# Indirect gathers and scatters issued without a bound on their indices

**Profiler page.** The page is one execution under the profiler, slowest core; times in us unless marked ns, Lnnn a source line. Parts: engine busy times, 40 slices in busy tenths (PEclk is TensorE's granted clock), DMA queues, the critical chain, the costliest instruction groups (busy, mean ns, idle before and its releaser), DMA issues. The chain is left out here.

```text
span 9038.2 us, 120240 instructions
## 1 busy us (share of the span) xinstructions
PE 6316.0 (70%) x25321; PEld 4065.1 (45%) x25321; DVE 5649.9 (63%) x15294; ACT 1204.3 (13%) x3633; POOL 5738.8 (63%) x4337
## 2 busy tenths in 40 slices
PE   3777774247777707999952899989994998554542
PEld 2677764136666503444432444444442554333331
DVE  8888887567777798887655856685301006444446
ACT  0111110034444400000013000000000003100000
POOL 0677776577777788888888566656663000577772
PEclk6555555577777755555556999999997999555555
DMA  7888883658888713444321999999984874211111
GB/s 314 288 305 311 308 297 73 172 131 229 230 231 227 218 0 62 73 72 65 53 16 1 321 318 329 328 332 321 315 264 140 302 270 186 85 50 50 50 50 33
DMA packets 1276670, 1676.31 MB, mean 185 GB/s; under 512 B 588422, under 2 KB 1072131, under 8 KB 1246693
## 3 DMA queue, kind: packets, MB, share of 16 engines
q1 hardware_dynamic: 886236, 1117.52, 38.0%
q0 software_dynamic: 338688, 205.34, 14.4%
q10 hardware_dynamic: 51600, 351.75, 9.8%
HBM read 1194.15 MB, written 480.42 MB: 185 GB/s over the span
## 5 line engine op out<-in xcount | busy, mean ns | idle before, releaser
L346 POOL DMA_INDIRECT wgt_t<-wsum,idx x832 | 1477.3, 1776 | 778.5 <-DMA wgt_t<-wsum,idx 436.6
L346 POOL DMA_INDIRECT cnt_t<-tot,idx x832 | 1510.7, 1816 | 432.1 <-issue 237.3
L342 POOL DMA_INDIRECT G<-rel_t,gi x880 | 890.4, 1012 | 1111.8 <-ACT gi L1192 844.1
L346 POOL DMA_INDIRECT rec_s<-slot,pos_i x896 | 922.9, 1030 | 503.7 <-issue 444.2
L342 POOL DMA_INDIRECT Z<-kv_t,bw x880 | 926.6, 1053 | 281.4 <-issue 271.9
L2154 PE MATMUL pS<-At,Z 128*128 128x448 f32 x2800 | 1078.5, 542 | 33.1 <-DMA At<-cnt_t 33.1
L1214 PE MATMUL pw<-oh,G 128*128 128x128 f32 x1760 | 574.0, 469 | 595.2 <-DVE oh L1230 402.9
L2154 PEld LDWEIGHTS pS<-At,Z 128*128 128x128 f32 x2800 | 524.9, 190 | 540.2 <-issue 496.8
L1214 PEld LDWEIGHTS pw<-oh,G 128*128 128x128 f32 x1760 | 416.3, 319 | 752.9 <-issue 489.8
L1926 PE MATMUL pw<-oh,Y 128*128 128x128 f32 x1760 | 697.3, 500 | 81.3 <-DVE Y L1947 81.2
L392 DVE SCALAR_TENSOR_TENSOR hit<-bk,keyC,early 128x512 bf16<-128x512 f32 x840 | 604.2, 745 | 123.1 <-DMA bk<-key_d 113.3
(11 more groups left out here) (454 smaller groups left out, 10253.5 us busy)
## 6 DMA issues: line engine op xcount, KB each, us to landing
At<-cnt_t SPq DMA_DIRECT2D x300, 1568.0 KB, 9.5
wgt_t<-zt ACTq DMA_DIRECT2D x100, 1568.0 KB
At<-wgt_t SPq DMA_DIRECT2D x100, 1568.0 KB, 8.0
cnt_t<-zt ACTq DMA_DIRECT2D x60, 1568.0 KB
cnt_t<-zt SPq DMA_DIRECT2D x40, 1568.0 KB
bk<-key_d SPq DMA_DIRECT2D x238, 256.0 KB, 3.8
Z<-q_t SPq DMA_DIRECT2D x880, 66.0 KB
u_d<-V SPq DMA_DIRECT2D x220, 256.0 KB
```

The source lines that it names most:

```text
L342: nc.gpsimd.indirect_dma_start(dst, None, table, bass.IndirectOffsetOnAxis(ap=idx.bitcast(U32), axis=0), bounds_check=bound[table.shape[0] ...
L346: nc.gpsimd.indirect_dma_start(table, bass.IndirectOffsetOnAxis(ap=idx.bitcast(U32), axis=0), src, None, bounds_check=bound[table.shape[0] ...
```

**Old kernel.**

| | before |
|---|---|
| median of 3 runs | 9035.54 us |
| profiled execution | 9040.19 us |
| its span | 9038.2 us |
| PE (matmul) busy | 6316.0 us, 70% |
| POOL (GpSimd) busy | 5738.8 us, 63% |
| DVE (VectorE) busy | 5649.9 us, 63% |
| ACT (ScalarE) busy | 1204.3 us, 13% |
| mean granted TensorE clock | 0.695 of full |
| software queue (indirect transfers) | 338,688 packets, 205.34 MB |

**Reference program.**

```python
# layer 0: attention over the edges; sums by source row
keys_j = einsum(Wk(edge_attr) * h_k[col], wkl_w) + wkl_b
ex = exp(qk - m[row]); alpha = ex / segment_sum(ex, row)[row]
aggr = segment_sum(alpha * msg(edge_attr, h_v[col]), row)
# layer 1: three rounds of a normalised neighbour sum
msg = (h @ W)[src] * norm[:, None]
h = segment_sum(msg, dst) + b
# layer 2: weighted neighbour sum
agg = segment_sum(edge_weight[:, None] * x[row], col)
# layer 3: messages by edge type
msgs = h_all[edge_type, col] * norm_w[:, None]
h = segment_sum(msgs, row)
```

**Patch.** The two helpers pass neither `bounds_check` nor `oob_is_err` to the indirect transfer. Before, a register with the last row number of the table was given along, and an index above it would have been skipped and reported as an error. The registers are still set by `set_bounds` ahead of each stage, and the indices are the same.

```diff
         def gather(dst, table, idx, s):
             nc.gpsimd.indirect_dma_start(dst, None, table, bass.IndirectOffsetOnAxis(ap=idx.bitcast(U32), axis=0),
-                                         bounds_check=bound[table.shape[0]], oob_is_err=True).then_inc(s.h, 16)
+                                         ).then_inc(s.h, 16)

         def scatter(table, idx, src, s, add=True):
             nc.gpsimd.indirect_dma_start(table, bass.IndirectOffsetOnAxis(ap=idx.bitcast(U32), axis=0), src, None,
-                                         bounds_check=bound[table.shape[0]], oob_is_err=True,
+                                         
                                          **({"compute_op": ALU.add} if add else {})).then_inc(s.h, 16)
```

**Effect.** The kernel needs nearly the same time, 0.43% less.

The kernel without bounds takes 8992.9 us at the median of 6 runs (8988.69 to 9005.24), against 9035.62 us of the kernel before in the same comparison (9021.36 to 9041.98, 6 runs). The ratio is 0.9957, with a 95% interval of 0.9944 to 0.9970: 42.7 us less.

A forecast was written before the change was run, and what follows sets the result against it. GpSimd's turn was taken to set the pace in most stages: 3000 turns x 0.04 us = 120 us off about 9035 us, giving an expected 8920 us, range 8640 to 9050; faster 0.59, same 0.28, slower 0.13.

The forecast's parts named there:

- one price for every transfer, times 3000 turns: Whole kernel: the check costs an estimated 0.04 us per transfer; some 3000 of 4320 turns are GpSimd's alone: 120 us.
- the weight chain is late there: End of the weight stage: TensorE waits 141.5 us for weight-table tiles, so GpSimd's chain is late, partly awaiting earlier scatters' landings.
- The counts: From about 3.1 ms on: counts and weights were said to run at GpSimd's turn too; no separate size.
- shorter spans reach the end nearly everywhere: Whole kernel: shorter transfers shorten the total, until PE at its low clock (691 of 910 us) or landings take over.
- The layer 3 stage: Last gather stage: GpSimd busy 890 of 1230 us for 880 gathers, 264 us of gaps, so it runs at GpSimd's turn.
- The record stage: First record stage: GpSimd busy 700 of 910 us for 680 scatters, 0.30 us gaps fill the rest, so GpSimd's turn.
- the check lies in the instruction's span: Every indirect transfer: spans hold the per-index work, so an index check would lie there; 0.30 us of issue follows each.
- The rival of a longer path without a bound: All transfers: another descriptor path adds 0.03 us each; with 3600 turns on the path about 9145 us; slower given 0.13.

The follow-up runs named there:

- the silent bound: Against the kernel before, gathers and plain scatters keep the bound but raise no error (oob_is_err off), accumulating scatters unchanged: 9050.79 us, ratio 0.9991 (0.9981 to 1.0000).

**Why the gain was forecast too large.**

The forecast was 8920 us, a gain of 115 us; the kernel took 8992.9 us, a gain of 42.7 us. The direction was right and the size was not.

**The main cause.** The gain comes from layer 3's 880 gathers. Without a bound the median one takes 945 instead of 1011 ns. In that stage GpSimd issues one gather after another and nothing else comes near its pace, so the stage shrank from 1157.2 to 1103.2 us, 54.0 us, close to 880 times the 62 ns that the mean lost. Layer 3 started 10.2 us later than before, which leaves 43.8 us of the profiled pair's span. With the bound taken from these gathers alone, the kernel gained 50.3 us (ratio 0.9947, 0.9930 to 0.9964), which within the intervals is as much as with all bounds off (ratio 0.9957, 0.9944 to 0.9970).

**The step that failed: one price for every transfer, times 3000 turns.** The prediction took 0.04 us for each indirect transfer, whatever its kind, and 3000 turns (a transfer and the gap up to the next) in which GpSimd alone sets the pace. The runs show another price for each kind of transfer, and a gain at the end of the kernel for 880 turns alone. (Record scatters write the sorted edges; accumulating scatters fill the tables of edge counts and weights.)

| transfer | x | median with bound | without | what reached the end |
|---|---|---|---|---|
| gather, layer 3 | 880 | 1011 ns | 945 ns | 54 us |
| gather, layer 0 | 880 | 1013 ns | 947 ns | none |
| record scatter | 896 | 972 ns | 960 ns | none shown (not run alone) |
| accumulating scatter | 1664 | 1553 ns | 1552 ns (its bound alone off), 1564 ns (all off) | no gain |

For gathers 0.04 us was too little (0.066), for the 2560 scatters far too much (0.012 and nothing). With the bound taken from the accumulating scatters alone the kernel took 9058.77 us against 9062.26 (ratio 0.9999, 0.9988 to 1.0010). The chains of counts and weights therefore ended no earlier, and TensorE's wait for the first weight tiles stayed at 140.5 us (141.5 before). That the weight chain is late there was read rightly; the bound had nothing to take off it. The counts were not GpSimd's turn alone: before the change TensorE waited only 14.1 us for the count table, and GpSimd, done with the counts, waited 35.6 us for VectorE ahead of the remaining weights, so time taken off the counts would first have met these waits.

**The pace of layer 0's pass.** The prediction held that shorter spans reach the end nearly everywhere, until another engine or the landings take over. In layer 0's pass something else took over at once. Before, GpSimd's gathers (926.6 us) and 880 gaps of 0.30 us filled 1191 of 1199 us there and it waited only 9.5 us for buffers, so it looked like the pace. With the bound taken from layer 0's gathers alone they got as short as layer 3's, and the kernel did not get faster (9069.27 against 9062.26 us, ratio 1.0009, 0.9999 to 1.0018): GpSimd waited 115.8 us for free buffers instead of 22.1. With a quarter of these gathers left out altogether the pass still took 1168 us, against 1201 with all of them. Two paces lay nearly on top of one another. The second isn't VectorE's load: with its counting left out the pass took 1217.5 us. TensorE's waits for record rows (169.4 us of 900) point at that landing, but this was only read, not isolated, and what sets the second pace stays open.

**What was right.** The layer 3 stage was read as GpSimd's alone, and was. The record stage was read the same way, and its last scatter does start 5.6 us earlier (1476.3 for 1481.9); but counts and weights come next on GpSimd, and layer 0 begins 3.7 us later, so none of it is shown to reach the end. That the check lies in the instruction's span and not in the issue gap was right too: the gap stayed at 0.30 us. The rival of a longer path without a bound did not come about: gathers and record scatters got shorter, and the accumulating ones did not get longer with their bound alone off.

The Trainium skill, "DMA: Bandwidth & Descriptors", section "SWDGE vs HWDGE vs iDMA", says that transfers issued from GpSimd have their descriptors computed by software on its cores. This agrees with the runs: with the same indices and bytes, two options of the call alone move the time of a gather from 1011 ns to 997 (no error report) and 945 ns (no bound).

**What stays open.** In the profiled pair layer 3 starts 10.2 us later without bounds. GpSimd takes up the remaining 672 weights at the same time in both (5018.4 before, 5018.3 us after), and its last weight scatter starts 9.2 us later (6897.3 for 6888.1). Between 5010 and 6930 us its scatters take 4.4 us more (1182.8 for 1178.4) and its waits for earlier landings 4.1 us more (439.1 for 435.0). With all bounds off the median accumulating scatter is 11 ns longer. The run with their bound alone off does not clear them: it shows that their own bound isn't what made them longer, and in it they were not longer. On another chip, kernels with single parts of the change started layer 3 anywhere from 7744.8 to 7761.4 us, so the 10.2 us may also be a spread between executions; no cause was shown.

**What to carry to other kernels.**

Price an option of an instruction for each kind of instruction that it is given to, not once for all: the same bound cost 66 ns on a gather, 12 on a plain scatter and nothing on an accumulating one. An engine without waits in a stage has shown that nothing there is slower than it, not that nothing is as slow: before counting a saving, look for a loop whose period is close to its turn. Where indices are in range by construction, dropping the bound on gathers in a stage of gathers alone is worth some 5% of the stage (54 of 1157 us).

**What the runs showed of the hardware.**

- The bound costs a gather of 128 rows 66 ns, of which reporting the error is 14 ns and the bound itself 52 ns. On 128-row plain scatters the silent bound changed nothing (median 972 ns, as in four kernels with the reporting bound); in three kernels without it the median was 958 to 960 ns.
- The median accumulating scatter took 1564 ns in kernels with all bounds off (1563 in one), but 1552 ns with its own bound alone off and 1552 to 1555 with it on. Some 10 ns go with something other than its own bound; what, was not found.
- Layer 0's pass took 1199 to 1218 us with the gathers at 1.01 or 0.95 us, and with a sixth of VectorE's work in it left out (576 for 695 us busy of 900).
